# Solve stage of a perceiver block: another order of the TensorE products between the solve's groups

## The diff under test

In a slot of a0: the value products of the next tile stand in three places (2 before step 1, 4 before step 2, the rest at the end) instead of at the end; the output products stand in three groups of 4; the query scores are one group instead of two halves and go to the output's bank `B_O`; the gate is made by 8 products of 32 columns (the high and low columns of its weight side by side) instead of 12 of 16, and VectorE adds the two column groups with one more operation. VectorE's weight quarter stands ahead of that sum. On ScalarE the copies of the keys (`take_k`) stand ahead of the exponentials of the query scores.

```diff
--- before.py
+++ after.py
@@ -607,8 +607,8 @@
                     return
                 take_a(g + 2)
                 take_q(g + 1)
+                take_k(g + 1)
                 exponentials(g)
-                take_k(g + 1)
                 take_v(g + 1)
 
             def slot(g):
@@ -844,7 +844,8 @@
                     n = a0_index(g)
                     dve.wait_ge(bcast0_loaded, 32)
                     dve.wait_ge(beta_mm, n + 1)
-                    nc.vector.tensor_tensor(beta[:, g % 2, :], ps[:, B_O, 0:NH], small_bc[:, 0, :],
+                    step(nc.vector.tensor_tensor(beta[:, g % 2, :], ps[:, B_O, 0:NH], small_bc[:, 0, :], ALU.add))
+                    nc.vector.tensor_tensor(beta[:, g % 2, :], beta[:, g % 2, :], ps[:, B_O, NH:2 * NH],
                                             ALU.add).then_inc(beta_ready, 1)
                 elif kind(g) == "a1":
                     a = attn_index(g)
@@ -907,7 +908,7 @@
 
             def causal_shift(g):
                 dve.wait_ge(score_mm, attn_index(g) + 1)
-                softmax_shift(B_V if kind(g) == "a0" else B_S, 0, cst[:, C_CAUSAL:C_STRICT], shifted)
+                softmax_shift(B_O if kind(g) == "a0" else B_S, 0, cst[:, C_CAUSAL:C_STRICT], shifted)
 
             def alibi_shift(g):
                 if g == stage_tiles("a1")[0]:
@@ -974,8 +975,8 @@
                 rotate_q(g + 1)
                 split_o(g - 1)
                 solve_step(g, 1)
+                quarter_beside_solve(g, 0)
                 take_rest(g + 1)
-                quarter_beside_solve(g, 0)
                 solve_step(g, 2)
                 rotate_k(g + 1)
                 quarter_beside_solve(g, 1)
@@ -1212,8 +1213,6 @@
                 a = attn_index(g)
                 if a:
                     pe.wait_ge(v_ready, a)
-                if is_attn(g - 1) and kind(g - 1) == "a0":
-                    pe.wait_ge(shifted, a)
                 if kind(g)[0] == "x":
                     b = ctx_index(g) % 2
                     slot = UNITS[UNIT[kind(g) + "kv"]][2][0]
@@ -1227,8 +1226,14 @@
                     a = attn_index(g)
                     pe.wait_ge(beta_w_ready, 1)
                     pe.wait_ge(o_ready, a - 1)
-                    yield from mm3(ps[:, B_O, 0:NH], lambda k: a_hi[:, g % 2, k, :], lambda k: a_lo[:, g % 2, k, :],
-                                   lambda k: beta_w[:, 0, k, :], lambda k: beta_w[:, 1, k, :], KT, beta_mm)
+                    for k in range(KT):
+                        for part in (a_hi, a_lo):
+                            last = nc.tensor.matmul(ps[:, B_O, 0:2 * NH].rearrange("p (a n) -> p a n", a=2),
+                                                    part[:, g % 2, k, :], beta_w[:, :, k, :],
+                                                    start=(k == 0 and part is a_hi), stop=(k == KT - 1 and part is a_lo))
+                            if k == KT - 1 and part is a_lo:
+                                last.then_inc(beta_mm, 1)
+                            yield
 
             def sign_project(g):
 
@@ -1296,12 +1301,12 @@
                     pe.wait_ge(shifted, a)
                 head_scores(B_S, kT, range(KT)).then_inc(kk_mm, 1)
 
-            def score_qk(g, half):
-
-                pe.wait_ge(v_ready, attn_index(g) + 1)
-                last = head_scores(B_V, qT, range(KT // 2 * half, KT // 2 * (half + 1)))
-                if half:
-                    last.then_inc(score_mm, 1)
+            def score_qk(g):
+
+                pe.wait_ge(o_ready, attn_index(g))
+                if not last_solve(g):
+                    pe.wait_ge(beta_ready, a0_index(g + 1) + 1)
+                head_scores(B_O, qT, range(KT)).then_inc(score_mm, 1)
 
             def o_transpose(g):
                 if not is_attn(g):
@@ -1389,22 +1394,22 @@
                 solve_step(g, 0)
                 o_transpose(g - 1)
                 issue(k)
+                issue(v, 2)
                 solve_step(g, 1)
-                issue(y, 2)
                 issue(beta_project(g + 1))
-                issue(y, 1)
+                issue(v, 4)
+                if last_solve(g):
+                    issue(y, 4)
                 solve_step(g, 2)
-                issue(y, 2)
-                score_qk(g, 0)
-                issue(y, 1)
+                score_qk(g)
+                issue(y, 4)
                 solve_step(g, 3)
-                issue(y, 1)
-                score_qk(g, 1)
                 if transposed_here(g) and not last_solve(g):
                     ln_transpose(g + 2)
                 qk_transpose(g + 1)
+                issue(y, 4)
+                last_solve_step(g)
                 issue(y)
-                last_solve_step(g)
                 issue(v)
 
             def slot(g):
@@ -1446,7 +1451,7 @@
                 if n == 0:
                     pe.wait_ge(qk_ready, 2 * TILES)
                 elif n == 2:
-                    pe.wait_ge(shifted, 2 * TILES)
+                    pe.wait_ge(v_ready, 2 * TILES)
                 elif n == 3:
                     pe.wait_ge(o_ready, 2 * TILES)
                 if n >= 4:
```

## What the kernel has to compute

```python
x = x + xattn0(layernorm(x), ctx);  x = x + attn0(layernorm(x));  x = x + ffn0(layernorm(x))
x = x + xattn1(layernorm(x), ctx);  x = x + attn1(layernorm(x));  x = x + ffn1(layernorm(x))

def attn0(hidden):                      # first layer's self-attention
    q, k, v = (hidden @ Wq), (hidden @ Wk), (hidden @ Wv)     # 16 heads of 32
    beta = hidden @ Wb + bb                                    # 512 -> 16
    q, k = rope(q, k)
    p = softmax_strictly_lower(k @ k.T * scale)
    A = I + p * beta
    u = solve_triangular(A, v, lower=True)
    o = softmax_causal(q @ k.T * scale) @ u
    return o @ Wo
```

## Where the time went without the edit

| | |
|---|---|
| time, median of 3 runs | 768.02 us (766.23 to 769.65) |
| the profiled execution's own time / its span | 766.29 us / 764.4 us |
| granted TensorE clock, mean | 0.98 |
| TensorE busy in the span | 702.8 us (92%) |
| VectorE / ScalarE / GpSimd busy | 72% / 37% / 13% |
| chain that ended last | TensorE 72%, VectorE 14%, issue 9%, ScalarE 3%, GpSimd 2% |
| stretch 105 to 360 us, which holds the eight solve slots | TensorE busy 233.45 of 255.00 us, VectorE 194.65, ScalarE 107.30; granted clock 0.99 |

### One profiled run, no edit

How to read it: one execution, slowest core, us unless ns; L and a number is a source line. 1 busy time by engine, 2 the same in 40 slices (tenths; PEclk the granted TensorE clock), 3 DMA queues, 4 the chain that set the end, 5 groups by cost and what they waited for, 6 DMA issues and landing times.

```text
span 764.4 us, 33976 instructions
## 1 busy us (share of the span) xinstructions
PE 702.8 (92%) x15594; PEld 582.4 (76%) x15594; DVE 551.6 (72%) x1039; ACT 279.1 (37%) x503; POOL 103.1 (13%) x191
## 2 busy tenths in 40 slices
PE   8799998989999999888879999997999999999965
PEld 7687886767777777676869898976887888877854
DVE  6799757868788777776764363448996777887764
ACT  4533342434535434353753342435442211121121
POOL 3210121111020110200001010102110101211121
PEclk9899999999999999999989999999999999999998
DMA  8334000010101001100220030005300000000001
GB/s 293 110 116 121 3 6 3 7 58 4 59 4 59 4 16 47 59 5 4 97 98 1 1 124 1 1 6 169 119 12 3 3 3 3 3 16 17 15 15 56
DMA packets 16654, 33.32 MB, mean 44 GB/s; under 512 B 2048, under 2 KB 2176, under 8 KB 16512
## 3 DMA queue, kind: packets, MB, share of 16 engines
q1 hardware_dynamic: 15856, 29.95, 11.5%
q0 software_dynamic: 512, 1.05, 0.7%
q10 hardware_dynamic: 144, 0.15, 0.1%
HBM read 29.05 MB, written 2.10 MB: 41 GB/s over the span
## 4 chain that ended last, share of the span: by engine, by line
PE 72%; DVE 14%; issue 9%; ACT 3%; POOL 2%; DMA 0%; DVEq 0%; ACTq 0%; POOLq 0%
PE ps L1255 15%; PE ps L1121 11%; PE ps L1462 10%; PE ps L1125 10%; PE ps L1123 10%; PE ps L1495 6%; PE ps L1155 3%; PE ps L1276 2%; PE ps L1245 2%; DVE stats L767 2%; PE ps L1317 1%; DVE row_max L788 1%; DVE sc L786 1%; DVE den L933 1%; PE ps L1286 1%
## 5 line engine op out<-in xcount | busy, mean ns | idle before, releaser
L1121 PE MATMUL ps<-wt,a_hi 128*128 128x512 f32 x252 | 105.5, 418 | 0.3 <-issue 0.2
L1125 PE MATMUL ps<-wt,a_lo 128*128 128x512 f32 x252 | 100.5, 399 | 0.0
L1123 PE MATMUL ps<-wt,a_hi 128*128 128x512 f32 x252 | 100.0, 397 | 0.0
L1255 PEld LDWEIGHTS ps<-solve 32*32 32x32 f32 x5120 | 71.0, 105 | 29.5 <-issue 21.2
L1255 PE MATMUL ps<-solve 32*32 32x64 f32 (+1 forms) x5120 | 79.9, 212 | 13.9 <-issue 8.3
L443 POOL TENSOR_SCALAR norm<-mean_var 128x1 f32<-128x1 f32 x48 | 13.9, 289 | 576.9 <-DVE mean_var L768 576.3
L1462 PE MATMUL ps<-a_hi,wt 128*128 128x256 f32 x320 | 76.3, 280 | 1.6 <-issue 1.2
L1462 PE MATMUL ps<-a_lo,wt 128*128 128x256 f32 x320 | 76.0, 279 | 0.0
L532 ACT ACTIVATE ex<-sc 128x512 f32<-128x512 f32 x32 | 20.2, 632 | 149.0 <-DVE sc L789 148.9
L1462 PEld LDWEIGHTS ps<-a_hi,wt 128*128 128x128 f32 x320 | 60.0, 188 | 2.1 <-issue 1.3
L512 ACT ACTIVATE xn<-xres,norm 128x512 f32<-128x512 f32 x48 | 38.9, 812 | 62.0 <-POOL norm L449 61.9
(11 more groups left out here) (133 smaller groups left out, 1441.8 us busy)
## 6 DMA issues: line engine op xcount, KB each, us to landing
raw<-gate_w SPq DMA_DIRECT2D x3, 1024.0 KB, 5.2
raw<-up_w SPq DMA_DIRECT2D x3, 1024.0 KB, 5.4
raw<-down_w SPq DMA_DIRECT2D x3, 1024.0 KB, 5.5
raw<-a_wqkv SPq DMA_DIRECT2D x3, 1024.0 KB, 5.2
raw<-x_wo SPq DMA_DIRECT2D x2, 1024.0 KB, 6.5
raw<-a_wo SPq DMA_DIRECT2D x2, 1024.0 KB, 5.3
out<-xres SPq DMA_DIRECT2D x8, 256.0 KB, 2.0
xres<-x SPq DMA_DIRECT2D x1, 1280.0 KB, 10.1
```

The lines of the kernel that those rows point to most:

```text
L1121: nc.tensor.matmul(dst, hi(k), w_hi_of(k), start=(k == 0), stop=False)
L1123: nc.tensor.matmul(dst, hi(k), w_lo_of(k), start=False, stop=False)
L1125: last = nc.tensor.matmul(dst, lo(k), w_hi_of(k), start=False, stop=(k == nk - 1))
L1255: last = nc.tensor.matmul(dst(h, rows), lhs(h, rows), rhs(h, rows), start=True, stop=True)
```

## A guess before measuring

TensorE was taken to bound the solve stage, busy 233.45 of 255.00 us. Gains of 3.5, 3 and 2.8 us sum to 9.3 us, about 1 us is given back, and 760 us was predicted, range 753 to 768.

## Timing with the edit

The edit cost 0.67% of the run time.

| | before | after |
|---|---|---|
| time, median of 20 runs each | 766.41 us (761.93 to 771.40) | 772.36 us (765.44 to 778.58) |
| the profiled execution's own time / its span | 766.29 / 764.4 us | 775.84 / 773.5 us |
| TensorE busy / products in the trace | 702.8 us / 15594 | 703.1 us / 15562 |
| granted TensorE clock, mean | 0.980 | 0.967 |

The kernel became slower: ratio 1.0067, 95% interval 1.0040 to 1.0094. Ratios leave out executions that lay over 1.5% above the fastest of the same kernel (two of the 20 of after, one of 10 in a later run), so they are not the plain quotients of the medians. The profiled execution of after lies 3.5 us above the median of its kernel, so it shows more loss (9.1 us of span) than the medians do (6 us).

What follows compares the result with a forecast made beforehand.

Steps and rivals of the forecast that it cites:

- three terms of the solve stage: Solve stage: fewer gate products 3.5 us, less waiting for ScalarE's copy 3 us, fewer regrouping turns 2.8 us.
- 9.3 us less 1: Solve stage: gains summing to 9.3 us, less about 1 us given back by ScalarE's new order delaying the exponentials.
- The first, 3.5 us: Gate in eight tiles: 12 products become 8, four times 0.11 us saved each, if 32 columns cost what 16 do.
- two value products would take 3 of the 4.5 us: Wait before step 1: two value products fill about half a microsecond of each of seven waits for ScalarE's matrix copy.
- The third, 2.8 us: Solve stage slots: two turns fewer between small and large products, with their drains, save about 0.35 us a slot.
- The rival named in the forecast: Solve stage: delayed exponentials hold up VectorE some 2.4 us a slot, 1 beyond idle; about 773 us; slower given 0.09.

Runs made afterwards that it cites:

- e4_gate_alone: The kernel before with only the gate of 8 products of 32 columns and VectorE's second addition, in the old order: 770.65 us against 763.79, ratio 1.0101.
- e6_gate_gatepad: The kernel before with the 8-product gate alone, plus 2 small unused products ahead of each tile's gate: 765.53 us against 765.16, ratio 0.9990.
- e5_change_gatepad: The whole change plus 2 small unused products ahead of each tile's 8 gate products: 760.53 us against 765.16 of the kernel before, ratio 0.9926.
- e1_pad_after: The changed kernel with 32 more float32 products between solve stage and second layer: 767.31 us against 763.79 of the kernel before, ratio 1.0059.

## Afterwards

### Why the prediction was wrong

The forecast was 760 us (range 753 to 768), faster by about 8 us, with 0.09 on slower; measured were 772.36 us against 766.41 us. It summed up three terms of the solve stage and took every other stage as fixed.

- **Main cause: the shorter gate moved the 16 KB steps of TensorE's instruction stream.** The change takes 4 products from each tile's gate, 32 in all. TensorE's instructions arrive in packets of 16.4 KB, about 256 entries, and where such a step falls into a run of small products, 128 of which took 1.29 us in the kernel before, TensorE can stop until the packet is there: all 131 such stops in the eight profiles ended 2.2 to 2.9 us after a packet had begun to move. With the 8-product gate put alone into the kernel before, it took 770.65 us against 763.79 (ratio 1.0101, 1.0053 to 1.0149); with two idle small products beside each gate, which make the stream as long as it was, the same kernel took 765.53 us against 765.16 (ratio 0.9990, 0.9950 to 1.0030). The whole change with those two products took 760.53 us against 765.16 (ratio 0.9926, 0.9887 to 0.9965). So the loss is in the place of the instructions and not in the gate's work.
- **Where it shows.** In the first cross-attention a stop of 2.24 us stands in the same group in all three profiles with the shorter stream (the change, the change with idle products behind the solve stage, the gate alone), and in none of the five others. That stage lasted 115.5 to 118.7 us in the three and 110.8 to 113.1 us in the five, 5.1 us more in the mean. In the profiled execution of the change the second cross-attention took 84.9 us instead of 73.1, with two more stops, of 4.77 and 3.21 us; each ended when a weight load of 1 MB was ending, during which no instruction packet had moved. The gate put alone into the kernel before has the stop of 2.24 us in its profile and not these two. One execution of each kernel was profiled, so how often the two come is not shown.
- **The clock adds to the price.** Behind the 2.24 us stop the granted clock was 0.51 between 108 and 115 us (1.00 there in the kernel before), and large products followed each other at 0.43 us (starts at 111.46 and 111.89 us) instead of 0.23 (105.75 and 105.98 us in the kernel before). In the second cross-attention the granted clock was 0.90 instead of 0.98; it was 0.50 in the 4 us behind the stop of 4.77 us and 0.57 in the 4 us behind that of 3.21 us. So a stop of 2.24 us goes with a stage that is some 5 us longer.
- **Step that failed: the change's whole effect was taken to lie in the solve stage, and the other stages were put at nothing without a reason.** The solve stage did give it: 239.6 us instead of 248.2 us in the two profiles, 8.6 us where the sum had 9.3 us less 1. The two cross-attentions took back 6.4 and 11.8 us in these profiles. The step missed that the 32 products taken out of TensorE's stream shift the places of its stops in later stages too: in the second cross-attention one moved from behind 45 of a group's 128 products to behind 77. The profile of before already had the warning: among the waits of TensorE's products from 105 to 360 us the largest entry was 8.9 us with no releaser ("issue"), twice the wait for ScalarE, and the forecast left it out.
- **The terms one by one.** The first, 3.5 us, came from a gate of 8 products of 32 columns instead of 12 of 16. That 32 columns cost what 16 do was right: the gate's products follow each other at 0.11 us in both. The 3.5 us are not seen by themselves, as the gate alone shortened the solve stage by 6.2 us in its profile and, with the two idle products, by 1.2 us. That two value products would take 3 of the 4.5 us of waiting for ScalarE's copy was wrong: the wait was 4.6 us in the change and 3.5 us in the change with the two idle products. The third, 2.8 us for fewer turns between large and small products, was not measured by itself; the new order with the gate of before shortened the solve stage by 9.2 us in its profile, and its time by 1.6 us (ratio 0.9981, 0.9953 to 1.0009), which leaves its own size open between these. With one term missed and two not seen apart, it is in part luck that the sum met the 8.6 us of the solve stage.
- **The rival named in the forecast did not happen.** It was that exponentials delayed by ScalarE's key copies would hold up VectorE by 1 us a slot and end at about 773 us (seven slots of 1 us on 768.02 us are 775). The measured 772.36 us is near that by chance. The exponentials were held up by the key copies, and VectorE waited up to 1.67 us for them, 7.3 us in all; but its wait for scores fell from 15.2 us to 5.1 us, so this lay mostly in time that was idle before, and the solve stage became shorter.

What stays open: why the packet that moved at about 100 us with the longer stream did not move until 106 us with the shorter one. The traces show that it was so, not what decides it. That a load holds up the packet was read from three places of two traces, with a fourth where a packet moved in the midst of a load, and was not tried by moving a load. That the two idle products act by the length of the stream alone is argued from the stops that went; no run put in another number of them. And with the new order other products stand at the steps inside the solve stage, so how much of the 0.7% is the order's own is not shown. The profiled execution of the gate alone is only 0.6 us slower than that of the kernel before, which was of another series, so where the 6.9 us between their medians lie is not seen in a trace.

### What to carry to other kernels

Where an engine works through hundreds of small instructions in a few microseconds (128 products in 1.29 us here), an idle time without a releaser in the midst of a group is worth a count. If such stops recur at a fixed number of instructions (19 of the kernel before's 27 of 0.3 us or more stand at one place in 256 entries), look at the stream and not only at the schedule: here 32 products fewer moved a stop by 32 products in a stage that the edit does not touch. Judge such an edit with the stream's length kept before calling it a loss or a gain; here two idle products in each tile were enough. Compare stage by stage first: the sign here was a loss of 6.4 and 11.8 us in stages that the edit all but leaves alone.

### What the runs showed of the hardware

- Two small products per tile, without use, went with 6.5 and 10.6 us less against the kernel before in its own series: the gate alone went from 6.9 us above it (770.65 against 763.79 us, e4_gate_alone) to 0.4 us above (765.53 against 765.16 us, e6_gate_gatepad), the whole change from 6.0 us above (772.36 against 766.41 us, after) to 4.6 us below (760.53 against 765.16 us, e5_change_gatepad).
- 32 float32 products of 32 x 32 added 64 products and 64 weight loads to the page (15626 of each in e1_pad_after, 15562 in after), so each stood as four entries in TensorE's stream. The 32 float32r products that the change takes out took off 32 of each (15594 to 15562), two entries for each product.
- Each of the 131 stops of 0.3 us or more at the one place in 256 entries, in the eight profiles together, ended 2.2 to 2.9 us after an instruction packet had begun to move.
- In three 1 MB weight loads the instruction packet came only as the load ended, and TensorE stood for 2.88 us (before, until 167.22 us), 4.77 us (after, until 533.90 us) and 3.21 us (after, until 561.92 us). In a fourth, in after, a packet moved in the midst, between 200.1 and 200.3 us.
